# Two-layer attention with experts: scores as 64-row tiles on alternating array halves, and keys moved inside SBUF

## The diff under test

Each head of a pair gets its own 64 rows: 16 rows per row group j (head and element), interleaved with the slots, so that one head lies in partitions 0 to 63 and the other in 64 to 127. The key stack loses its second copy. Maxima are split into two bf16 parts instead of three. The four matmuls of a pair alternate between the halves, and wait once for both banks. Key parts are copied from SBUF to SBUF, six copies per batch element, without the store to DRAM; the copies of the second layer's first four elements are issued inside the expert loop. The last stage places its blocks in other buffers.

```diff
-SROW = 2 * DK
-SROWS = SLOTS * SROW
-MROW = P - 2 * 3
+SROW = P // (2 * DK)
+KROWS = P // 2
+MROW = KROWS - 2
...
-        kstack = sb("kstack", [P, RING, 2, PAIRS, S], BF16)
+        kstack = sb("kstack", [P, RING, PAIRS, S], BF16)
...
-        def keys_sp(sp, L):
-
-            for i in range(SLOTS):
-                keys_slot_sp(sp, L, i, slice(2 * S if L == 0 else 0, B * S), "kd_stored")
...
-            sp.dma_start(kd[L][SROW * i:SROW * i + SROW, :, tokens].rearrange("q p t -> (q p) t"), kp[:, K_SLOT[i], tokens]).then_inc(sm(done, L), 16)
+        def keys_sp(sp, L, n):
+
+            sp.wait_ge(sm("a_k", L), (n // 2 + 1) * (1 + L))
+            sp.wait_ge(sm("d_k", L), n // 2 + 1)
+            for i, c in enumerate(K_SLOT):
+                sp.dma_start(kstack[i:P:SROW, n % RING, :, :], kp[:, c, S * n:S * n + S]).then_inc(sm("k_loaded", n % RING), 16)
...
-            for i in (2, 3):
-                G.memset(kst_f[:, 2048 * i:2048 * i + 2048], 0.0).then_inc(sm("kzero"), 1)
+            G.memset(kst_f[:, 2048:4096], 0.0).then_inc(sm("kzero"), 1)
...
-            V.memset(neg, -1.0).then_inc(sm("neg"), 1)
-            for i in (0, 1):
-                V.memset(kst_f[:, 2048 * i:2048 * i + 2048], 0.0).then_inc(sm("kzero"), 1)
+            V.memset(neg[:, :], -1.0).then_inc(sm("neg"), 1)
+            V.memset(kst_f[:, 0:2048], 0.0).then_inc(sm("kzero"), 1)
...
-                        for r in range(2):
-                            sp.dma_start(kstack[r:SROWS:2, n % RING, r, :, :], kd[L][r:SROWS:2, :, S * n:S * n + S]).then_inc(sm(f"k_loaded{L}", n % RING), 16)
+                    keys_sp(sp, L, n)
...
-                        k = SROW * i
-                        sp.dma_start(qstack[k:k + SROW, n % RING, :, :], qparts[:, n % 2, c, :]).then_inc(sm("q_loaded", n % RING), 16)
+                        sp.dma_start(qstack[i:P:SROW, n % RING, :, :], qparts[:, n % 2, c, :]).then_inc(sm("q_loaded", n % RING), 16)
...
-                    sp.dma_start(qstack[MROW:P, n % RING, :, :], mt[:, n % 2, :]).then_inc(sm("m_loaded", n % 2), 16)
+                    for c in range(2):
+                        sp.dma_start(qstack[MROW + c:P:KROWS, n % RING, :, :], mt[2 * PAIRS * c:2 * PAIRS * c + 2 * PAIRS, n % 2, :]).then_inc(sm("m_loaded", n % 2), 16)
...
-                    pl(G.tensor_scalar(mparts[:, :, :, 0, :], m_, 1.0, None, ALU.mult))
-                    pl(G.tensor_tensor(r_, m_, mparts[:, :, :, 0, :], ALU.subtract))
-                    pl(G.tensor_scalar(mparts[:, :, :, 1, :], r_, 1.0, None, ALU.mult))
-                    G.tensor_tensor(mparts[:, :, :, 2, :], r_, mparts[:, :, :, 1, :], ALU.subtract).then_inc(sm("mx_ready"), 1)
+                    pl(G.tensor_scalar(mparts[:, :, 0, :, :], mx[:, n % 2], 1.0, None, ALU.mult))
+                    G.tensor_tensor(mparts[:, :, 1, :, :], mx[:, n % 2], mparts[:, :, 0, :, :], ALU.subtract).then_inc(sm("mx_ready"), 1)
...
-                        if u >= 3:
-                            pe.wait_ge(*upto("exp_done", L, u - 2))
...
+                    if ut >= 2:
+                        pe.wait_ge(*upto("exp_done", L, ut - 1))
+                    for t in range(TPB):
+                        for i in range(2):
+                            k = KROWS * i
+                            last = T.matmul(st_bank[(ut + i) % 3][:, S * t:S * t + S], kstack[k:k + KROWS, b % RING, s, P * t:P * t + P],
+                                            qstack[k:k + KROWS, b % RING, s, :], start=(t == 0), stop=(t == 1), skip_group_check=True)
+                            if t == 1:
+                                last.then_inc(sm("st_done"), 1)
...
+                    if ua >= 2:
+                        pe.wait_ge(*upto("red_done", L, ua - 1))
...
+                    for t in range(TPB):
+                        for i in range(2):
+                            k = KROWS * i
+                            last = T.matmul(a_bank[(ua + i) % 3][:, S * t:S * t + S], qstack[k:k + MROW, n % RING, p, P * t:P * t + P],
+                                            kstack[k:k + MROW, n % RING, p, :], start=(t == 0), stop=(t == 1), skip_group_check=True)
+                            if t == 1:
+                                last.then_inc(sm("a_done"), 1)
...
-                if 12 <= i < 12 + SLOTS:
-                    keys_slot_sp(sp, 1, i - 12, slice(0, B * S), "kd_stored")
+                if i in (12, 14, 16, 18):
+                    if i == 12:
+                        sp.wait_ge(*upto("st_done", 0, 16 * B))
+                        sp.wait_ge(*upto("a_done", 0, 16 * B))
+                    keys_sp(sp, 1, (i - 12) // 2)
```

More of the change, by code:

```diff
@@ L68, in emit @@
             parts_ready=B, q_evac=2 * B, q_loaded=16 * SLOTS * (B // RING), mt_evac=B, mt_done=B, mx_ready=B,
-            m_loaded=16 * (B // 2), v_ready=B, xn_ready=B, bias_added=B, xn2_ready=B, t_done=B, ot_evac=B,
+            k_loaded=16 * SLOTS * (B // RING), m_loaded=32 * (B // 2), v_ready=B, xn_ready=B, bias_added=B, xn2_ready=B, t_done=B, ot_evac=B,
             ont_done=B, ont_evac=B, ott_done=B, norm_done=B, y_done=B, x_done=B)
@@ L95, in emit @@
         mx = sb("mx", [P, 2, TPB, 2, PAIRS])
-        mr = sb("mr", [P, TPB, 2, PAIRS])
-        mparts = sb("mparts", [P, TPB, 2, 3, PAIRS], BF16)
-        mt = sb("mt", [2 * 3 * PAIRS, 2, S], BF16)
+        mparts = sb("mparts", [P, TPB, 2, 2, PAIRS], BF16)
+        mt = sb("mt", [2 * 2 * PAIRS, 2, S], BF16)
         ot = sb("ot", [P, 2, S])
@@ L159, in emit @@
         ex_flat = ex[:, :, :, :, :].rearrange("p a b c d -> p (a b c d)")
-        neg = ex_flat[0:3 * RING, 0:PAIRS * S // 2].bitcast(BF16)
-        kst_f = kstack[:, :, :, :, :].rearrange("p a b c d -> p (a b c d)").bitcast(F32)
+        neg = sb("neg", [KROWS, S], BF16)
+        kst_f = kstack[:, :, :, :].rearrange("p a b c -> p (a b c)").bitcast(F32)
         qst_f = qstack[:, :, :, :].rearrange("p a b c -> p (a b c)").bitcast(F32)
-        kd = [nc.dram_tensor(f"kd{i}", (SROWS, PAIRS, B * S), BF16, kind="Internal").ap() for i in range(2)]
         xs_d = nc.dram_tensor("xs_d", (E8 * REG + P, D), F32, kind="Internal").ap()
@@ L183, in perm @@
         def perm(ap):
-            return ap.rearrange("a (p r d) -> a d r p", r=2, d=DK)
+            return ap.rearrange("a (p j) -> a j p", p=PAIRS)
         def as_perm(ap):
-            return ap.rearrange("a (d r p) -> a d r p", r=2, d=DK)
+            return ap.rearrange("a (j p) -> a j p", p=PAIRS)
         def flat(ap):
@@ L221, in keys1_act @@
             act.wait_ge(sm("ld_w"), 16 * 12)
-            act.wait_ge(sm("kd_stored", 0), 16 * SLOTS)
+            for i in range(RING):
+                act.wait_ge(*upto("k_loaded", 0, 16 * SLOTS * (B // RING), i))
             for c in range(4):
@@ L265, in prologue_sp @@
             sp.wait_ge(sm("neg"), 1)
-            sp.wait_ge(sm("kzero"), 4)
+            sp.wait_ge(sm("kzero"), 2)
             for r in range(2):
-                k = MROW + 3 * r
-                sp.dma_start(kstack[k:k + 3, :, r, :, :].rearrange("k a p t -> k a (p t)"), neg).then_inc(sm("neg_stored"), 16)
+                k = KROWS * r + MROW
+                sp.dma_start(kstack[k:k + 2, :, :, :].rearrange("k a p t -> k (a p t)"), neg[:, :]).then_inc(sm("neg_stored"), 16)
             sp.wait_ge(sm("qzero"), 2)
[L272 to L277, removed]
-            for r in range(2):
-                sp.dma_start(kstack[r:SROWS:2, 0, r, :, :], kd[0][r:SROWS:2, :, 0:S]).then_inc(sm("k_first"), 16)
         def prologue_act(act):
@@ L378, in attention_sp @@
             for b, s in steps:
-                if L == 0 and (b, s) == (-3, 0):
-                    first_keys_sp(sp)
                 n = b + 3 if b < 0 else b + 2
-                if s == 0 and ok(n) and (b < 0 or n >= 3) and (L == 1 or b >= -2):
+                if s == 0 and ok(n) and (b < 0 or n >= 3) and (L == 0 or n >= RING):
                     if n >= RING:
                         sp.wait_ge(*upto("st_done", L, 16 * (n - RING) + 16))
[L385 to L389, removed]
-                            sp.dma_start(kstack[r:SROWS:2, n % RING, r, :, :], kd[L][r:SROWS:2, :, S * n:S * n + S]).then_inc(sm(f"k_loaded{L}", n % RING), 16)
+                    keys_sp(sp, L, n)
                 n = parts_at(b, s) if b != -1 else 2 if s == 7 else None
@@ L396, in attention_sp @@
                             sp.wait_ge(*upto("parts_ready", L, n + 1))
-                        k = SROW * i
-                        sp.dma_start(qstack[k:k + SROW, n % RING, :, :], qparts[:, n % 2, c, :]).then_inc(sm("q_loaded", n % RING), 16)
-                if L == 0 and (b, s) == (-2, 2):
-                    keys_sp(sp, 0)
+                        sp.dma_start(qstack[i:P:SROW, n % RING, :, :], qparts[:, n % 2, c, :]).then_inc(sm("q_loaded", n % RING), 16)
                 if L == 0 and s == 2 and ok(b):
@@ L458, in attention_pool @@
                         pool.wait_ge(*upto("mt_done", L, n))
-                    m_, r_ = mx[:, n % 2], mr[:, :, :, :]
```

(42 more changed lines are left out.)

## The program it belongs to

```python
# x, ctx: (8, 256, 128) float32; 16 heads of 8 elements
def attention(q, k, v):                       # per head
    scores = einsum('bhqd,bhkd->bhqk', q, k) * 8 ** -0.5
    return einsum('bhqk,bhkd->bhqd', softmax(scores), v)

x = x + attention(layernorm(x), ctx, ctx) @ w_out.T + b_out
x = x + top1_expert_ffn(layernorm(x), Wr, W1, W2)     # 8 experts, gelu, hidden 512
x = x + attention(layernorm(x) @ W_Q + b_Q, ctx @ W_K + b_K, ctx @ W_V + b_V) @ W_O + b_O
x = x + quantised_gated_ffn(layernorm(x), w_gate, w_up, w_down)   # hidden 384
```

## The kernel as it stood

| | before |
|---|---|
| median of 3 runs | 502.71 us (501.74 to 504.11) |
| profiled execution, its own time, from first to last instruction | 500.4 us |
| TensorE matmul busy | 360.4 us (72%) |
| VectorE busy | 378.9 us (76%) |
| ScalarE busy | 261.1 us (52%) |
| GpSimd busy | 159.3 us (32%) |
| mean granted TensorE clock | 0.877 |
| chain that ended last: TensorE, VectorE, issue, ScalarE | 47%, 20%, 13%, 6% |

### Its profile

One profiled execution on the slowest core, in us unless ns is written; L12 is line 12 of the kernel. 1 busy time (PEld: TensorE's weight loads), 2 busy tenths in 40 slices (PEclk: granted clock), 3 DMA queues, 4 the chain that ended last, 5 costly groups with the idle time before them and its releaser, 6 DMA issues.

```text
span 500.4 us, 9468 instructions
## 1 busy us (share of the span) xinstructions
PE 360.4 (72%) x3001; PEld 236.1 (47%) x3001; DVE 378.9 (76%) x1216; ACT 261.1 (52%) x526; POOL 159.3 (32%) x351
## 2 busy tenths in 40 slices
PE   0238999999999548999813889999999815950037
PEld 0112566666665335989701246666665403410037
DVE  7699999999973554574346999999999352789892
ACT  1110477767778126334301067777787712699841
POOL 0832234546553277300073334453432010000000
PEclk9999999999999658999965579999999975985559
DMA  8156343233311012145124113221210000000002
GB/s 220 44 143 236 108 111 96 74 97 108 94 45 60 5 57 61 49 174 191 48 63 107 42 44 79 65 63 52 58 45 2 3 1 0 1 0 0 0 2 84
DMA packets 54175, 34.14 MB, mean 68 GB/s; under 512 B 4950, under 2 KB 51030, under 8 KB 54126
## 3 DMA queue, kind: packets, MB, share of 16 engines
q1 hardware_dynamic: 48862, 29.47, 20.1%
q10 hardware_dynamic: 4240, 1.97, 1.6%
q0 software_dynamic: 1024, 2.10, 1.4%
HBM read 16.26 MB, written 10.49 MB: 53 GB/s over the span
## 4 chain that ended last, share of the span: by engine, by line
PE 47%; DVE 20%; issue 13%; ACT 6%; DMA 5%; POOL 5%; SPq 2%; ACTq 1%; POOLq 0%; DVEq 0%
PE ps L755 10%; PE ps L722 8%; PE ps L742 7%; DVE mx L642 6%; PE ps L995 3%; DMA qstack<-mt 3%; PE ps L1207 3%; PE ps L986 3%; PE ps L1201 3%; DVE am L1116 2%; PE ps L792 2%; DVE kstack L1132 1%; PE ps L780 1%; PE ps L818 1%; PE ps L771 1%
## 5 line engine op out<-in xcount | busy, mean ns | idle before, releaser
L642 DVE TENSOR_REDUCE mx<-ps 128x2 f32<-128x512 f32 x256 | 172.8, 686 | 9.4 <-PE ps L742 9.0
L513 ACT ACTIVATE ex<-ps 128x512 f32<-128x512 f32 x256 | 137.8, 603 | 24.5 <-PE ps L722 23.1
L742 PE MATMUL ps<-kstack,qstack 122*128 122x256 bf16 x512 | 95.3, 302 | 13.1 <-DVE mx L642 8.5
L722 PE MATMUL ps<-qstack,kstack 128*128 128x256 bf16 x512 | 80.9, 279 | 4.7 <-ACT ex L513 3.2
L755 PE MATMUL ps<-ex,vpad 128*32 128x256 f32 x1024 | 68.5, 385 | 0.1
L742 PEld LDWEIGHTS ps<-kstack,qstack 122*128 122x128 bf16 x512 | 45.8, 102 | 45.3 <-DVE mx L642 32.8
L722 PEld LDWEIGHTS ps<-qstack,kstack 128*128 128x128 bf16 x512 | 46.5, 100 | 23.7 <-ACT ex L513 11.6
L1207 PE MATMUL ps<-w3t,kstack 128*128 128x128 f32 x96 | 13.2, 309 | 39.0 <-ACT kstack L1088 39.0
L755 PEld LDWEIGHTS ps<-ex,vpad 128*32 128x32 f32 x1024 | 26.7, 109 | 24.8 <-issue 11.1
L490 POOL TENSOR_SCALAR xn<-x,nw,nmr 128x128 f32<-128x128 f32 x32 | 14.1, 447 | 57.4 <-DVE nmr L604 57.1
L1207 PEld LDWEIGHTS ps<-w3t,kstack 128*128 128x128 f32 x96 | 13.0, 224 | 39.9 <-ACT kstack L1088 39.9
(11 more groups left out here) (189 smaller groups left out, 628.0 us busy)
## 6 DMA issues: line engine op xcount, KB each, us to landing
kstack<-kd SPq DMA_DIRECT2D x32, 192.0 KB, 3.0
qstack<-qparts SPq DMA_DIRECT2D x96, 64.0 KB, 2.6
w<-in_L_ffn_W SPq DMA_DIRECT2D x16, 256.0 KB, 3.1
kd<-c SPq DMA_DIRECT2D x6, 512.0 KB, 2.7
kd<-c SPq DMA_DIRECT2D x6, 384.0 KB, 3.6
ot<-xs_d SPq DMA_DIRECT2D x23, 64.0 KB, 1.8
ys_d<-on SPq DMA_DIRECT2D x23, 64.0 KB, 1.6
ctxt<-in_ctx SPq DMA_DIRECT2D x4, 256.0 KB, 6.3
```

The lines of the kernel that those rows point to most:

```text
L513: C.activation(ex[:, n % 4, r, :, :], st_bank[u % 3][:, :].rearrange("p (k q) -> p k q", k=2), ACT.Exp, scale=ISQ).then_inc(sm("exp_done"), 1)
L642: V.reduce_max(mx[:, n % 2, :, r, p], a_bank[u % 3][:, :].rearrange("q (t k) -> q t k", t=2), AX.X).then_inc(sm("red_done"), 1)
L722: last = T.matmul(st_bank[u % 3][:, S * t:S * t + S], kstack[:, b % RING, r, s, P * t:P * t + P], qstack[:, b % RING, s, :], start=(t == 0 ...
L742: last = T.matmul(a_bank[u % 3][:, S * t:S * t + S], qstack[0:MROW, n % RING, p, P * t:P * t + P], kstack[0:MROW, n % RING, r, p, :], star ...
```

## Expected

VectorE's free time was taken to bound the bodies' gain, and SyncE's issues the expert stage. 502.7 - 2 (bodies) - 3 (last steps) - 1.8 (start) + 12 (expert stage) = 508 us, range 497 to 517.

## On the chip

New time over old: 1.033, so slower.

The changed kernel takes 519.22 us (median of 4 runs, 515.91 to 521.41) against 502.76 us before (median of 4 runs): 1.033 times the time, interval 1.0286 to 1.0374. It is 3.3% slower. The forecast of slower was right; the time of 508 us was not, and 519.22 us lies above the range of 497 to 517 us.

What follows compares the result with a forecast made beforehand.

Steps and rivals of the forecast that it cites:

- The forecast of slower: Whole kernel: slower than before by over 0.5%, given a chance of 0.65.
- +12 us: Expert stage: six key stores, about 2.6 us, become 24 copies, 16 us of SyncE issue, little of it hidden.
- the credit for the bodies of attention: Attention bodies: VectorE's free time bounds the gain at about 4.5 us a layer; 1 us a layer credited, -2 us.
- with little reserve: Attention bodies: query copies stand behind key copies and maxima on SyncE and start about 3 us later.
- The gain that should outweigh the delay: Attention bodies: row tiles give TensorE room and recover VectorE's free time, at most about 4.5 us a layer.
- The credit for the tails: Each layer's last steps: VectorE has half its time free, ScalarE 12.41 of 15 us busy; -1.5 us a layer, -3 us.
- -1.8 us was counted: Kernel start: one of two key-buffer memsets on GpSimd goes, half of 3.50 us on the chain.

Runs made afterwards that it cites:

- both edits: Changed kernel with the second layer's key copies issued behind the expert loop and the bodies' key copies ahead of the copies of the maxima: 499.46 us, ratio 0.9928.
- the two made from it: That kernel with each pair's score matmuls two of one half, then two of the other: 498.12 us; and with each head also waiting for its own bank: 497.46 us.

## Review

### Why the prediction was wrong in its size

**The main cause of the slowdown is 24 key copies in SyncE's queue inside the expert loop, where six stores stood before, and the prediction foresaw it, nearly in its size.** It counted +12 us; the loop, from the first to the last store of expert output, went from 49.9 to 63.4 us, +13.5 us of the 17.0 us between the profiles. With the copies issued behind the loop instead, it took 49.8 us and the whole kernel 507.5 us. The kernel before, with its own six stores cut into 24, had a loop of 59.7 us and took 510.8 us. So the number of issues on one queue is enough for most of the loss. The way to the time is a chain of three waits: the store of an expert tile stands behind six copies; VectorE may not overwrite that tile's buffer until the store has landed (13.5 us of waits in the loop, 3.1 before); and TensorE waits for VectorE (9.6 us, 1.4 before). The Trainium skill (DMA: Bandwidth & Descriptors, Issuing engines are not separate DMA queues) calls the time that a sequencer needs to initiate a DMA usually small relative to the DMA itself. The trace differs here: issues followed each other at 0.64 us, beside 2.0 us from issue to landing, and as landings overlap and issues do not, 24 of them took 15.4 us.

By the traces, part of the 13.5 us came through TensorE's clock. In the loop the mean granted clock was 0.92, against 1.00 before the change and 1.00 with the copies behind the loop. After TensorE had been busy 5.01 of 8 us, from 241 to 249 us, the clock stood at 0.51 from 249 to 256 us, almost all of it at the lower of its two levels (1.2 and 2.4 GHz), and eight matmuls on the chain took 1.71 us where eight of the same kind soon after took 0.89. An estimate of the loss from these rows of the chain is about 3 us. No run tested the clock alone.

**The step that failed is the credit for the bodies of attention.** The prediction saw that the query copies would start about 3 us later "with little reserve", and still credited a gain of 1 us a layer. From the first to the last row maximum the layers took 4.7 and 2.2 us longer. Ten times TensorE stood for query copies, 13.7 us in all. Issuing the key copies earlier, ahead of the copies of the maxima, so that the query copies no longer stand behind them, cut this wait to 1.1 us and the two stretches by 3.7 and 2.9 us; the kernel then took 510.3 us although the expert loop was left as it was. The mechanism, late query copies, was seen; the term was mis-sized, and its sign with it: -2 us was counted, +6.8 us came. The gain that should outweigh the delay was missing too: without the delay the two bodies took 218.3 us, against 218.1 before the change.

**The credit for the tails came in part.** In the last steps of a layer, where the maxima are done, -3 us was counted for both layers. From the last maximum to the last addition of attention's output to x the layers took 24.3 and 21.5 us before, and 23.0 and 20.9 us after: -2.0 us in all. TensorE looked like the limit there, busy 13.90 of 15 us, but ScalarE with 12.41 us was close behind. What the first layer gained was lost before the expert loop: from that addition to the first store of an expert tile 30.3 us passed in place of 28.9. The granted clock was 0.56 from 198.0 us to this store at 201.7 us. With the copies behind the loop, the same program up to there, it was 0.98 from 190 us to the first store at 202.9 us, and the stretch took 29.0 us.

**What held:** the start. One of two memsets of the key buffer on GpSimd went, half of 3.50 us on the chain, and the first row maximum came 1.9 us earlier (-1.8 us was counted).

**What bounds the row tiles.** They do what they are meant to on TensorE: from the first matmul of one kind to the first of the next, four matmuls take 0.23 us in place of 0.44, and score matmuls fall from 176 to 110 us busy. The Trainium skill (TensorEngine Tiling (Array Packing), Overview) has up to twice the speed for a contraction of at most 64 rows. The trace agrees, with 0.23 against 0.44 us. The Trainium skill (TensorEngine Tiling (Array Packing), Performance Considerations) adds that tiling does not speed up the evacuation of PSUM. The trace agrees: VectorE's 256 maxima, read from PSUM, take 173 us before and after, at 0.68 us each. VectorE was already busy 95% of the body. With both groups of key copies moved, those of the second layer behind the expert loop and those of the bodies ahead of the maxima, the kernel takes 499.5 us, 0.7% less than before; with the halves in turn and not alternating 498.1 us, and with a wait per head as well 497.5 us, with intervals that overlap. So neither the order of the halves nor the grouped wait made the slowdown.

The changes by stretch sum up: -1.9 us at the start, +6.8 in the bodies, -0.6 from the last maxima on (the tails and what follows up to the first store), +13.5 in the expert loop and -0.9 in the rest, which the prediction left out, make +16.9 us; the profiled spans differ by 17.0 us. Of the sum's error, 8.8 us are the bodies, 2.4 us what was counted for the tails and 1.5 us the loop. The loop's share is the less certain: with the loop unchanged and only the bodies' copies moved, it took 59.9 us.

### What to carry to other kernels

Count the issues on a queue, not the bytes: a copy inside SBUF that saves a round trip through DRAM can cost more than it saves when it takes six transfers, each with 0.6 us of issue, on a queue that other transfers share in program order. Before moving transfers onto a queue, list what stands behind them there and when it is needed; the cure here was only to issue the same copies elsewhere, which took back 11.7 us in one place and 9.0 us in the other (6.6 us of these 9.0 in the bodies, by the profiles). And where two engines are both over 90% busy, a faster one is worth at most what the other has free.

### What the runs showed of the hardware that was not expected

The order of the halves made no difference to TensorE's pace: with two matmuls on one half and then two on the other, four took 0.23 to 0.25 us from one group to the next, as with the alternating order (0.23 us).

With the row tiles TensorE got its full clock later. At the start of the second layer VectorE's maxima alone set the pace, and TensorE idles between them. The stretches of the kernel before and then of the kernel with both edits (busy us of each engine, then the granted clock):

```profile
289.00:293.00 4.00, 3.64 (x15) 1.65 (x16) 4.00 (x14) 1.51 (x3) 0.44 (x1) 0.50 0.36 92
293.00:297.00 4.00, 3.32 (x25) 2.03 (x22) 4.00 (x15) 3.10 (x6) 1.88 (x7) 0.89 0.11 29
297.00:301.00 4.00, 4.00 (x50) 2.16 (x48) 3.82 (x12) 2.22 (x5) 1.07 (x4) 1.00 0.02 4
```

```profile
293.00:297.00 4.00, 2.58 (x22) 1.17 (x24) 3.97 (x12) 2.85 (x6) 2.31 (x7) 0.50 0.21 55
297.00:301.00 4.00, 3.63 (x34) 1.21 (x30) 2.96 (x11) 1.08 (x2) 0.53 (x2) 0.50 0.00 0
301.00:305.00 4.00, 3.50 (x46) 1.54 (x44) 3.58 (x11) 3.51 (x8) 0.00 (x0) 0.96 0.02 4
```

Both started their first maximum of this layer at 273 us. Before the change TensorE was busy 3.64 of 4 us and went from 1.2 to 2.4 GHz at about 294 us; with the row tiles it was busy 2.58 of 4 us and went up at about 301 us. In between VectorE ran short: 2.96 us busy of 4, against 3.82. The layer's second batch element took 14.45 us there against 12.99. That this is the clock's doing was read from the traces, and no run tested it alone.

The clock also fell in the middle of the work. In the first layer of the kernel after TensorE was busy 1.95 of 3.7 us from 102.0 to 105.7 us, with a wait of 1.75 us for query copies, and from 105 to 110 us the granted clock was 0.66; over all the first layer's maxima the kernel before had 1.00. In the expert loop the clock stayed at 1.00 in the five kernels with few issues there (before, copies behind the loop, both edits, and the two made from it) and fell to 0.91 to 0.94 in the three with 24. So a late transfer can cost more than the wait itself. That is read from the traces, and no run changed the clock alone.
